# Expert rows scaled and added into memory by the scatter, in place of a sum in the last stage

## The edit

The first part writes the normed rows a second time, to `sum_d`, which has 128 spare rows behind it. `route` stores the shares to memory on GpSimd's queue, and names for each slot its share and its row in `sum_d` (empty slots get a spare row). In the expert loop GpSimd gathers a tile's 128 shares by a third indirect DMA, VectorE multiplies the expert rows by them, and the scatter adds them to `sum_d`. The wait for a scatter's landing stands ahead of the next scatter, after two gathers. In `combine` each pair has buffers of its own, only sums are loaded, all residuals come in during the expert stage, and VectorE takes the moments of the next pair before the shift of this one.

```diff
+def sum_of(a, b):
+
+    return a["sum_d"][b * T:(b + 1) * T, :].rearrange("(p t) n -> p t n", p=P)
...
-    y_d = dram("expert_rows", [B, P, NT * TOPK, D], F32)
+    sum_d = dram("expert_sums", [B * T + P, D], F32)
+    share_d = dram("shares", [ROWS_OUT, 1], F32)
...
                             sp.dma_start(hn_d[b], o[o_at][:, :, :]).then_inc(stored[x_at], 16)
+                            sp.dma_start(sum_of(a, b), o[o_at][:, :, :]).then_inc(sum_begun[o_at], 16)
...
+                pool.wait_ge(shares_ready, 1)
+                pool.dma_start(a["share_d"].rearrange("(b p r) n -> p b (r n)", b=B, p=P), share_of[:, :, :].rearrange("p (b t) k -> p b (t k)", b=B)).then_inc(a["share_stored"], 16)
...
-                then(dve.tensor_scalar(dest[:, :], named[:, :], 0.0, 2.0 * ROWS_OUT, ALU.is_equal, ALU.mult))
-                then(dve.tensor_tensor(dest[:, :], dest[:, :], named[:, :], ALU.add))
-                then(dve.tensor_scalar(dest_of[:, :], dest[:, :], -1.0, None, ALU.add))
-                then(dve.tensor_scalar(row_i[:, :], named[:, :], -1.0, 0.0, ALU.add, ALU.max))
-                then(dve.tensor_scalar(row_of[:, :], row_i[:, :], TOPK.bit_length() - 1, None, ALU.logical_shift_right))
+                then(dve.tensor_scalar(name_of[:, :], named[:, :], -1.0, 0.0, ALU.add, ALU.max))
+                then(dve.tensor_scalar(row_of[:, :], name_of[:, :], TOPK.bit_length() - 1, None, ALU.logical_shift_right))
+                then(dve.tensor_copy(spare_row[:, :], spare_i[:, :]))
+                then(dve.tensor_scalar(dest[:, :], named[:, :], 0.0, spare_row[:, 0:1], ALU.is_equal, ALU.mult))
+                then(dve.tensor_tensor(dest_of[:, :], dest[:, :], row_of[:, :], ALU.add))
...
-                for q in range(RING):
-                    sp.dma_start(flat_pair(a["c_h"][q]), a["hn_d"][2 * q:2 * q + 2].rearrange("b p t n -> p b (t n)")).then_inc(a["c_loaded"][q], 16)
-                    sp.dma_start(flat_pair(a["c_x"][q]), a["xb_d"][2 * q:2 * q + 2].rearrange("b p t n -> p b (t n)")).then_inc(a["c_loaded"][q], 16)
...
-                def store(n, k, use, copies):
+                def load_share(n, k, copies):
+
+                    pool.tensor_copy(name_now[k][:, :], column(name_of, n)).then_inc(pool_step, 1)
+                    wait_alone(pool, pool_step, copies + 1, pool_passed)
+                    pool.indirect_dma_start(share_now[k][:, :], None, a["share_d"],
+                                            bass.IndirectOffsetOnAxis(ap=name_now[k][:, :].bitcast(U32), axis=0)).then_inc(share_loaded[k], 16)
+
+                def landed(k, use):
+
+                    wait_alone(pool, y_stored[k], use * 16 + 16, pool_passed)
+                    pool.sem_inc(y_free, 1)
+
+                def store(n, k, copies):
                     wait_alone(pool, y_done, n + 2, pool_passed)
                     pool.tensor_copy(dest_now[k][:, :], column(dest_of, n)).then_inc(pool_step, 1)
                     wait_alone(pool, pool_step, copies + 1, pool_passed)
-                    pool.indirect_dma_start(a["y_d"].rearrange("b p t n -> (b p t) n"), bass.IndirectOffsetOnAxis(ap=dest_now[k][:, :], axis=0),
-                                            y[k][:, :], None, bounds_check=ROWS_OUT - 1, oob_is_err=False).then_inc(y_stored[k], 16)
-
-                    pool.wait_ge(y_stored[k], use * 16 + 16)
-                    pool.sem_inc(y_free, 1)
+                    pool.indirect_dma_start(a["sum_d"], bass.IndirectOffsetOnAxis(ap=dest_now[k][:, :], axis=0), y[k][:, :], None,
+                                            bounds_check=B * T + P - 1, oob_is_err=True, compute_op=ALU.add).then_inc(y_stored[k], 16)
                 for n in range(3):
                     load(n, n % 2, n)
-                with pool.Fori(0, LAST // 2) as it:
+                pool.wait_ge(a["share_stored"], 16)
+                load_share(0, 0, 3)
+                load(3, 1, 4)
+                load_share(1, 1, 5)
+                store(0, 0, 6)
+                with pool.Fori(0, LAST // 2 - 1) as it:
                     for k in range(2):
                         n = it * 2 + k + 1
-                        load(n + 2, 1 - k, it * 4 + k * 2 + 3)
-                        store(n - 1, k, it, it * 4 + k * 2 + 4)
-                store(LAST, LAST % 2, LAST // 2, LAST // 2 * 4 + 3)
+                        load(n + 3, k, it * 6 + k * 3 + 7)
+                        load_share(n + 1, k, it * 6 + k * 3 + 8)
+                        landed(k, it)
+                        store(n, 1 - k, it * 6 + k * 3 + 9)
+                done = LAST // 2 - 1
+                load(LAST + 2, 0, done * 6 + 7)
+                load_share(LAST, 0, done * 6 + 8)
+                landed(0, done)
+                store(LAST - 1, 1, done * 6 + 9)
+                landed(1, done)
+                store(LAST, 0, done * 6 + 10)
+                landed(0, done + 1)
                 pool.wait_ge(loaded[0], 16 * (LAST // 2 + 2))
+
+            @block.sync
+            def _(sp):
+                sp.wait_ge(y_done, 6)
+                for n in range(PAIRS):
+                    sp.dma_start(flat_pair(a["c_x"][n]), a["xb_d"][2 * n:2 * n + 2].rearrange("b p t n -> p b (t n)")).then_inc(a["c_loaded"], 16)
...
-                def add_down(n, k, x):
+                def add_down(n, k, x, use):
                     dve.wait_ge(y_free, n + 1)
                     dve.wait_ge(y_ready, n + 3)
-                    dve.tensor_tensor(y[k][:, :], y_ps[:, 0:D], bdn[:, bass.ds(x, 1), :].rearrange("p e n -> p (e n)"), ALU.add).then_inc(y_done, 1)
+                    dve.tensor_tensor(y[k][:, :], y_ps[:, 0:D], bdn[:, bass.ds(x, 1), :].rearrange("p e n -> p (e n)"), ALU.add).then_inc(y_summed, 1)
+                    dve.wait_ge(share_loaded[k], use * 16 + 16)
+                    dve.wait_ge(y_summed, n + 1)
+                    dve.tensor_scalar(y[k][:, :], y[k][:, :], share_now[k][:, 0:1], None, ALU.mult).then_inc(y_done, 1)
...
             @block.sync
             def _(sp):
-                sp.dma_start(g2[:, :], a["ln2_g"].partition_broadcast(P)).then_inc(small, 16)
-                for n in range(PAIRS):
-                    q = n % RING
-                    if n >= RING:
-                        sp.wait_ge(out_stored[q], 16 * (n // RING))
-                        sp.dma_start(flat_pair(hb[q]), a["hn_d"][2 * n:2 * n + 2].rearrange("b p t n -> p b (t n)")).then_inc(head_loaded[q], 16)
-                        sp.dma_start(flat_pair(xb[q]), a["xb_d"][2 * n:2 * n + 2].rearrange("b p t n -> p b (t n)")).then_inc(head_loaded[q], 16)
-                    sp.dma_start(flat_pair(yb[q]), a["y_d"][2 * n:2 * n + 2].rearrange("b p t n -> p b (t n)")).then_inc(y_loaded[q], 16)
-                for n in range(PAIRS - RING, PAIRS):
-                    sp.wait_ge(out_stored[n % RING], 16 * (n // RING + 1))
+                for n in every:
+                    for m in range(2):
+                        sp.dma_start(hb[n][:, m * NT:(m + 1) * NT, :], sum_of(a, 2 * n + m)).then_inc(sums_loaded[n], 16)
+                    if n == 0:
+                        sp.dma_start(g2[:, :], a["ln2_g"].partition_broadcast(P)).then_inc(small, 16)
+                sp.wait_ge(out_stored, 16 * PAIRS)
...
-                def add_rows(n):
-
-                    q = n % RING
-                    dve.wait_ge(head_loaded[q], 32 * (n // RING + 1))
-                    dve.wait_ge(y_loaded[q], 16 * (n // RING + 1))
-                    for j in range(TOPK):
-                        for t in range(QT):
-                            s.done(dve.scalar_tensor_tensor(out=hb[q][:, t, :], in0=yb[q][:, t * TOPK + j, :], scalar=share_of[:, n * QT + t, j:j + 1],
-                                                            in1=hb[q][:, t, :], op0=ALU.mult, op1=ALU.add))
-                        s.wait()
+                def find_moments(n):
+                    dve.wait_ge(sums_loaded[n], 32)
                     for t in range(QT):
-                        s.done(dve.bn_stats(stats[q][:, t, :], hb[q][:, t, :]))
+                        s.done(dve.bn_stats(stats[n][:, t, :], hb[n][:, t, :]))
...
-                    s.done(dve.tensor_tensor(hb[q][:, :, :], hb[q][:, :, :], rows, ALU.mult))
+                    if n == 0:
+                        dve.wait_ge(small, 16)
+                        dve.tensor_scalar(g2[:, :], g2[:, :], tanh_g[:, 3:4], None, ALU.mult).then_inc(row_ready, 1)
+                        dve.wait_ge(row_ready, 1)
+                        dve.wait_ge(shifted_loaded, 16 * PAIRS)
+                    s.done(dve.tensor_tensor(hb[n][:, :, :], hb[n][:, :, :], rows, ALU.mult))
                     s.wait()
-                    dve.tensor_tensor(hb[q][:, :, :], hb[q][:, :, :], xb[q][:, :, :], ALU.add).then_inc(finished, 1)
-
-                dve.wait_ge(small, 16)
-                dve.tensor_scalar(g2[:, :], g2[:, :], tanh_g[:, 3:4], None, ALU.mult).then_inc(row_ready, 1)
-                dve.wait_ge(row_ready, 1)
```

(88 more changed lines are left out.)

24 lines of the change are left out of this document (15 added, 9 removed).

## The computation

```python
def _L1_ffn_ref(x, w_qkv, w_o, g1, b1, wg, w1, bb1, w2, bb2, g2, b2):
    ...
    h = layernorm(x + o, g1, b1)
    probs = jax.nn.softmax(h @ wg, axis=-1)
    topv, topi = jax.lax.top_k(probs, K)
    topv = topv / topv.sum(-1, keepdims=True)
    w = (topv[..., None] * jax.nn.one_hot(topi, E, dtype=h.dtype)).sum(-2)
    h1 = jax.nn.gelu(jnp.einsum('bsd,edf->ebsf', h, w1) + bb1[:, None, None, :])
    y = jnp.einsum('ebsf,efd->ebsd', h1, w2) + bb2[:, None, None, :]
    moe = jnp.einsum('ebsd,bse->bsd', y, w)
    return layernorm(h + moe, g2, b2)
...
x = x + jnp.tanh(g_ffn[1]) * _L1_ffn_ref(_layernorm(x, axis=-1), ...)
```

## The kernel as it stood

| what | value |
|---|---|
| time, median of 3 | 2556.57 us (2547.52 to 2560.78) |
| the profiled execution, its own time | 2577.39 us |
| its span | 2575.0 us |
| TensorE busy | 2187.5 us (85%) |
| VectorE busy | 1586.2 us (62%) |
| ScalarE busy | 1388.9 us (54%) |
| GpSimd busy | 1168.6 us (45%) |
| DMA, mean over the span | 122 GB/s |

### Profiler output for the unedited kernel

How to read it: one execution, slowest core, us unless ns; L and a number is a source line. 1 busy time by engine, 2 the same in 40 slices (tenths; PEclk the granted TensorE clock), 3 DMA queues, 4 the chain that set the end, 5 groups by cost and what they waited for, 6 DMA issues and landing times. The chain is left out here.

```text
span 2575.0 us, 52660 instructions
## 1 busy us (share of the span) xinstructions
PE 2187.5 (85%) x17577; PEld 1565.6 (61%) x17578; DVE 1586.2 (62%) x4073; ACT 1388.9 (54%) x2454; POOL 1168.6 (45%) x2040
## 2 busy tenths in 40 slices
PE   1888886988889999989899999999837999999950
PEld 1454454655556655555566666766527999999950
DVE  3788777743444787776777777787554444443337
ACT  3688874544546777776677788777601222222212
POOL 5555423566655553332332347887601333333323
PEclk9999997999999999999999999999956999999985
DMA  6877826325456765555455445556273111111125
GB/s 185 217 190 183 186 76 151 91 89 153 115 155 161 184 179 122 132 129 130 109 134 126 114 110 118 138 123 139 53 231 134 33 36 36 36 35 34 35 84 196
DMA packets 225776, 314.22 MB, mean 122 GB/s; under 512 B 36011, under 2 KB 159911, under 8 KB 219306
## 3 DMA queue, kind: packets, MB, share of 16 engines
q1 hardware_dynamic: 205322, 263.37, 40.7%
q0 software_dynamic: 13728, 35.68, 4.6%
q10 hardware_dynamic: 6528, 12.58, 1.3%
HBM read 215.02 MB, written 98.33 MB: 122 GB/s over the span
## 5 line engine op out<-in xcount | busy, mean ns | idle before, releaser
L1178 ACT ACTIVATE ex<-t_ps 128x512 f32<-128x512 f32 (+1 forms) x1280 | 685.6, 579 | 206.4 <-PE t_ps L1084 152.8
L1494 DVE TENSOR_REDUCE mx<-s_ps 128x2 f32<-128x512 f32 (+1 forms) x1024 | 658.7, 684 | 196.3 <-PE s_ps L1055 114.6
L1084 PE MATMUL t_ps<-qs,ks 123*128 123x256 bf16 x2048 | 363.7, 281 | 28.9 <-ACT ex L1178 14.9
L1107 PE MATMUL pv_ps<-ex,va 128*17 128x256 f32 (+1 forms) x5120 | 324.4, 381 | 1.1 <-POOL ex L1248 0.5
L1846 PEld LDWEIGHTS x_up_ps<-x_rows_t,x_wnow 128*128 128x128 f32 x2272 | 267.3, 193 | 5.3 <-issue 0.9
L1084 PEld LDWEIGHTS t_ps<-qs,ks 123*128 123x128 bf16 x2048 | 174.1, 100 | 157.8 <-ACT ex L1178 75.6
L1846 PE MATMUL x_up_ps<-x_rows_t,x_wnow 128*128 128x128 f32 x2272 | 267.9, 277 | 1.1 <-DVE x_pre L1909 0.7
L1172 ACT ACTIVATE qs<-tr_ps 27x2048 bf16<-27x2048 bf16 x128 | 239.5, 1871 | 52.7 <-PE tr_ps L1068 49.7
L1876 ACT ACTIVATE x_rows_t<-x_rt_ps 128x256 f32<-128x256 f32 x72 | 27.7, 385 | 442.1 <-PE x_rt_ps L1835 442.1
L1856 PE MATMUL x_y_ps<-wdn,x_act 128*128 x1136 | 257.1, 379 | 0.7 <-DVE x_y L1917 0.7
L1061 PE MATMUL s_ps<-ks,qs 99*128 99x256 bf16 (+1 forms) x1024 | 191.9, 290 | 59.9 <-DVE mx L1494 48.5
(11 more groups left out here) (317 smaller groups left out, 3994.0 us busy)
## 6 DMA issues: line engine op xcount, KB each, us to landing
q_parts<-pq SPq DMA_DIRECT2D x128, 192.0 KB
qs<-q_parts SPq DMA_DIRECT2D x64, 384.0 KB
qs<-q_parts SPq DMA_DIRECT2D x192, 128.0 KB
k_parts<-pk SPq DMA_DIRECT2D x96, 192.0 KB
ks<-k_parts SPq DMA_DIRECT2D x96, 192.0 KB
ks<-k_parts SPq DMA_DIRECT2D x288, 64.0 KB
ks<-ctx_k_parts SPq DMA_DIRECT2D x64, 192.0 KB
ks<-ctx_k_parts SPq DMA_DIRECT2D x192, 64.0 KB
```

Of the source, the lines that this page charges most:

```text
L1084: last = pe.matmul(dst[:, t * T:(t + 1) * T], key[0:ROWS, h, t * P:(t + 1) * P], qs[q_at][0:ROWS, h, :], start=True, stop=True)
L1107: last = pe.matmul(pv_ps[i * VS:i * VS + VW, q0:T], val[:, t, k * QH + i, :], e, start=r == 0 and t == 0, stop=r == srcs - 1 and t == NT - ...
L1178: act.activation(ex[:, n % EXPS, 0:w], t_ps[n % 2][:, 0:w], ACT.Exp).then_inc(t_read, 1)
L1494: dve.tensor_reduce(dst, s_ps[n % S_BANKS][:, :].rearrange("p (a b) -> p a b", a=dst.shape[-1]), AX.X, ALU.max).then_inc(s_read, 1)
```

## Expected

The prediction took TensorE to bound the expert stage (7.25 us a tile) and VectorE the last stage (8.61 us a pair). Savings of 33 + 3 less 3 us costs, off 2556.6 us, gave about 2523 us, range 2508 to 2558 us.

## Timing with the edit

The kernel now needs 1.6% less time.

The changed kernel takes 2513.97 us (median of four runs, 2509.41 to 2518.34), and the kernel before beside it 2556.0 us (2547.52 to 2560.78). The ratio is 0.9839, with a 95% interval of 0.9808 to 0.987: 42 us less, between 33 and 49 us. The profiled execution after took 2513.7 us, near its median. The profiled one of before took 2577.39 us, 17 us above the slowest of its timed runs; its routing ended at 1951.0 us, 16 to 25 us later than in two other traces with the same first part. So the spans of the two traces are not subtracted here, only their stages. Fifteen more runs of the kernel before, taken beside the experiments, have a median of 2550.03 us (2544.06 to 2555.3), so a few of the 42 us may be scatter between rounds.

The account below looks back on a forecast made before the run.

Parts of the forecast that it names:

- 8 x 4.1 = 33 us: Last stage: each of 8 pairs falls from 8.61 us to about 4.5 us with gaps, saving 33 us.
- all of it lay on the path: Last stage: the 33 us saved on pairs and 3 us at the first pair all lie on the path setting the end.
- the forecast's two terms: Last stage, per pair: 3.38 us of adding expert rows and 0.93 us waiting for GpSimd's root both go, leaving 4.30 us.
- The first pair was to start 3 us earlier: Start of last stage: 0.5 MB loaded, not 1 MB, before VectorE begins, and no gain-row multiply first; 3 us won.
- the forecast's upper figure: Expert stage: GpSimd's two gathers and store take 6.3 us a tile, perhaps 6.8 us with register work, under TensorE's 7.25 us.
- The way in which the forecast saw the kernel end slower: Expert stage: slow adding scatter makes GpSimd pace tiles; at 8.0 us a round, about 2576 us; chance of slower 0.14.
- The costs, 3 us in all: Last landing 1 to 2 us longer from adding in memory, plus 0.25 MB more written per batch beside attention; 3 us.

## Looking back

### Why the prediction was right, and where a step of it missed

The changed kernel takes 2514.0 us against 2556.0 us, 42 us less (ratio 0.9839, 0.9808 to 0.987); forecast were 2523 us and 33 us less (33 us and 3 us won in the last stage, 3 us of costs).

**The main cause is the last stage.** From VectorE's first work on a pair to the end it takes 41.11 us and not 75.69 us: 34.6 us of the 42. There VectorE set the pace, and the additions of the expert rows left it. With the 64 additions put back into the changed kernel the stage took 65.45 us, 24.3 us more, and the kernel 2541.6 us. The other 10.2 us came with sums in place of expert rows, a buffer per pair and the new order; about 8 us of them are pairs that fell from 8.61 us to 7.58 us, where VectorE no longer stood 0.93 us for GpSimd's root. The forecast had 8 x 4.1 = 33 us for this stage: right in size, a pair went from 8.61 us to 4.17 us where 4.5 us was expected.

**That all of it lay on the path was right for the change as a whole, and would have been wrong for the additions alone.** With only the additions left out of the kernel before, the stage fell by 18.2 us and not by 27 us: from the fifth pair on, once the ring of four buffers had to be refilled, VectorE waited 1.4 to 3.4 us for the 1 MB of expert rows. The change took away the limit and the next one together.

**The wait for GpSimd's root (1/sqrt of the variance) was hidden, as forecast, but the forecast's two terms do not simply add.** The forecast took 3.38 us of additions and 0.93 us of waiting off a pair. With the additions in place hiding the wait is worth 1.03 us (8.61 to 7.58 us). Without them it is worth 0.56 us: with the old order put back into the changed kernel a pair took 4.73 us and not 4.17 us, held by ScalarE's pass (0.41 us of wait) and not by the root, and the stage took 4.0 us more. The sum, 4.44 us off a pair, came out close to the forecast 4.1 us.

**The first pair was to start 3 us earlier, for 0.5 MB of load and not 1 MB, and without the small multiply of the gain row ahead of it.** From the first load's issue to VectorE's first work it took 3.3 us and not 7.0 us. The multiply had no part in it: VectorE still stood 2.50 us behind it for the rows.

**The tiles stayed at TensorE's 7.245 us, as forecast, and GpSimd's round came out at the forecast's upper figure, in part by luck.** The forecast had 6.3 us by its rows, perhaps 6.8 us with the loop's register work, and took the issue of the adding scatter as that of the plain one, 1.02 us. It is 1.65 us, and landing takes 3.9 us and not 2.5 us. The round, without the 0.34 or 0.59 us that GpSimd idles, is 6.90 or 6.66 us: the room left for register work covered the longer issue, which the forecast had not priced. With one gather more per tile GpSimd had no pause left, a tile took 9.13 us and the kernel 134.9 us more. The way in which the forecast saw the kernel end slower, GpSimd pacing the tiles, was half a microsecond a tile away. The Trainium skill, in "DMA: Bandwidth & Descriptors", section "Rules for kernel authors", says that an accumulating DMA reads its destination and writes it later with nothing held in between, and asks for a wait on the earlier one's semaphore. That wait is kept here, between one scatter and the next. No run here shows a lost addition; the 1.4 us by which adding lands later than a plain store agrees with a read ahead of the write, but does not show one.

**The costs, 3 us in all, were too small at one place.** From the end of VectorE's work on the last tile to the first load of the last stage it took 12.4 us and not 6.7 us, 5.7 us lost: 0.3 us until GpSimd copies the scatter's row numbers, 1.8 us for issue and landing of the last scatter, and 3.6 us because GpSimd's drain at the end of the block grew from 2.84 to 6.47 us. What sets the drain stays open. It was 2.836 us in three traces of kernels with the old expert stage and 6.472 us in three with the new one; 8.80 us with a plain scatter in the new one, and 4.19 us with one more gather a tile. So it grows neither with the adding nor with the number of indirect DMAs.

**A gain of 6.9 us was not in the forecast.** It asked what the loads cost in the last stage, and not what the early ones held up. Ahead of the expert loop SyncE had to issue eight of them before any engine could go on (4.1 us), and the first gather then shared the DMA engines with them (2.8 us). Moved alone, in the kernel before, these loads gave the 6.9 us at once (12.78 to 5.89 us) and nothing in the end (ratio 1.0005, 0.9992 to 1.0019): behind the first tiles they held up a scatter's landing, for which GpSimd waited 5.17 us and not 2.07 us, the gather behind it came late, and two tiles took 6.5 us too long. The changed kernel loses 1.2 us there with loads of the same size; its gathers run a tile earlier and don't stand behind a landing, which is the likely reason, though no run changes that alone.

The balance in us, from the traces: 6.9 won ahead of the first tile, 0.1 in the tiles, 5.7 lost behind the last one, 3.7 won at the first load, 34.6 won in the pairs, which makes 39.6. So the forecast's 33 us stand 6.6 us under the traces, and 4.2 us of these are the 6.9 us that it did not see less the 2.7 us by which its costs were too small.

### What to carry to other kernels

When work leaves the engine that paces a stage, look for the next limit before counting all of it: here the loads into a ring of four buffers would have kept 9 us of 27. Price an indirect DMA by GpSimd's whole round and not by its landing; three of them and their copies fill 6.8 us of a tile's 7.245 us here, and an adding scatter is dearer at the issue than a plain one. A large load moved out of a busy place goes to another: here it cost 6.5 us where the next gather stood behind a scatter's landing, and 1.2 us where the gathers had been issued ahead.

### What the runs showed of the hardware

- The same two steps of GpSimd on 4 columns take 0.24 and 1.05 us while VectorE rests, and 1.18 and 1.98 us where they start while VectorE multiplies or adds two tiles in SBUF. A second step that started 0.01 us ahead of such a multiply took 1.04 us. The Trainium skill, in "GPSIMD Engine Reference", section "Specifications", says that GpSimd shares its SBUF interfaces with VectorE and contends with VectorE's instructions that have two inputs in SBUF. By that rule, the trace agrees: the step of 0.24 us that starts within a multiply of 1.22 us ends 0.08 us after it.
- A gather of 128 rows of 1 KB and one of 128 single values cost GpSimd the same to issue, 1.00 and 0.96 us, each with about 0.8 us between the copy of its indices and the issue.
- GpSimd waited 5.17 us for a scatter's landing beside 4 MB of plain loads, and 2.07 us without them.
- A scatter of 128 rows of 1 KB that adds took GpSimd 1.65 us to issue and 3.9 us to land, one that overwrites 1.03 us and 2.5 us (medians of 69 in the same loop).
- GpSimd's drain at the end of a block that has issued indirect DMAs took 2.84 to 8.80 us. It was 2.836 us in the three traces with the old expert stage and 6.472 us in the three with the new one; what sets it is open.
